# V projection of a cross-attention and FFN kernel: five fp32r products in place of two fp32 products

### Which function is being tuned?

```python
q = x @ Wq                                   # x: 2048 x 256, layer-normed
k, v = jnp.split(context @ Wkv, 2, axis=-1)  # context: 1601 x 192, k and v: 1601 x 1024
k = jnp.concatenate([nk, k], axis=2)         # nk, nv: null_kv[0], null_kv[1] for each head
v = jnp.concatenate([nv, v], axis=2)
sim = jnp.einsum('bhid,bhjd->bhij', q * sqrt_scale, k * sqrt_scale)
attn = jax.nn.softmax(jnp.where(full_mask, sim, max_neg), axis=-1)
out = jnp.einsum('bhij,bhjd->bhid', attn, v)
out = out.transpose(0, 2, 1, 3).reshape(b, -1, INNER) @ Wout
```

### Which lines change?

The context (turned over) and the V weights are each split in a high part (a copy to fp32r by ScalarE) and a low part (the difference, by VectorE). Rows 0 to 127 of the contraction take three products: high x high, low x high, high x low. The remaining 64 rows are stacked in one operand `c1`, high in partitions 0 to 63 and low in 64 to 127, against `whi[1]` and `wlo[1]`, whose weights stand twice, one copy in each half of the partitions: two products. New P jobs of the head do the splitting, before each K job. The 7 V parts that stood between the K jobs, and 10 more, now stand behind the last K job. The layer-norm statistics of the last two quarters of x, and the normalising of the last three, move on VectorE behind the last K job. The null value is no longer a row of the weights: two transfers copy it to the scratch, and the store of its tile leaves its row out, in two transfers.

```diff
-V_BESIDE_K = [0, 2, 2, 3]
+V_FIRST = 17
+V_CUT = 6 * P
+PARTS = {0: [("T1", 0), ("T3", 0)], 1: [("W", 0)], 2: [("W", 1)], 3: [("T1", 1), ("T3", 1)]}
...
     for c in range(4):
-        order += [("K", c)] + [next(values) for _ in range(V_BESIDE_K[c])]
+        order += [("P",) + part for part in PARTS[c]] + [("K", c)]
+    order += [next(values) for _ in range(V_FIRST)]
...
-            sp.dma_start(wv1[0:CDIM - P, :], wkv[P:CDIM, INNER:2 * INNER]).then_inc(ld_wv, 16)
+            for r in range(2):
+                sp.dma_start(wv1[rows(r), :], wkv[P:CDIM, INNER:2 * INNER]).then_inc(ld_wv, 16)
...
+            for g in range(2):
+                sp.dma_start(v_dram[:, NULL_ROW, NULL_TILE, rows(g)],
+                             null_kv[1:2, :].broadcast_to([PAIRS, HD])).then_inc(v_null, 16)
...
+            def high_part(what, r):
+
+                cols = slice(V_CUT, KPAD) if r else slice(0, V_CUT)
+                if what == "W":
+                    act.wait_ge(ld_wv, 48)
+                    act.activation(whi[r][:, :], (wv1 if r else wv0)[:, :], ACT.Copy).then_inc(v_hi, 1)
+                elif what == "T1":
+                    act.wait_ge(tr_free, CT_N)
+                    act.activation(chi0[:, cols], cT0[:, cols], ACT.Copy).then_inc(v_hi, 1)
+                else:
+                    act.activation(c1[rows(0), cols], cT1[rows(0), cols], ACT.Copy).then_inc(v_hi, 1)
...
+            def low_part(what, r):
+
+                dve.wait_ge(v_hi, next(low_parts))
+                cols = slice(V_CUT, KPAD) if r else slice(0, V_CUT)
+                if what == "W":
+                    dve.tensor_tensor(wlo[r][:, :], (wv1 if r else wv0)[:, :], whi[r][:, :].bitcast(F32), ALU.subtract).then_inc(v_lo, 1)
+                elif what == "T1":
+                    dve.tensor_tensor(clo0[:, cols], cT0[:, cols], chi0[:, cols].bitcast(F32), ALU.subtract).then_inc(v_lo, 1)
+                else:
+                    dve.tensor_tensor(c1[rows(1), cols], cT1[rows(0), cols], c1[rows(0), cols].bitcast(F32), ALU.subtract).then_inc(v_lo, 1)
...
-            normalise(1)
-            beside_k = {0: lambda: statistics(2), 1: lambda: statistics(3), 2: lambda: normalise(2), 3: lambda: normalise(3)}
             for j, job in HEAD:
                 if job[0] == "K":
                     rest_of_keys(job[1], j, None)
-                    beside_k[job[1]]()
+                    if job[1] == 3:
+                        statistics(2)
+                        statistics(3)
+                        for c in range(1, 4):
+                            normalise(c)
+                elif job[0] == "P":
+                    low_part(*job[1:])
...
-                    pe.matmul(ps_v[h % 2], cT0[:, keys], wv0[:, cols], start=True, stop=False)
+                    pe.matmul(ps_v[h % 2], chi0[:, keys], whi[0][:, cols], start=True, stop=False)
+                    pe.matmul(ps_v[h % 2], clo0[:, keys], whi[0][:, cols], start=False, stop=False)
+                    pe.matmul(ps_v[h % 2], chi0[:, keys], wlo[0][:, cols], start=False, stop=False)
                 else:
-                    pe.matmul(ps_v[h % 2], cT1[:, keys], wv1[:, cols], start=False, stop=True).then_inc(vh_made, 1)
+                    pe.matmul(ps_v[h % 2], c1[:, keys], whi[1][:, cols], start=False, stop=False)
+                    pe.matmul(ps_v[h % 2], c1[:, keys], wlo[1][:, cols], start=False, stop=True).then_inc(vh_made, 1)
```

More of the change, by code:

```diff
@@ L147, in plan_head @@
     for job in order:
-        if job[0] in ("CT", "XT", "V"):
+        if job[0] in ("CT", "XT", "V", "P"):
             out.append((None, job))
@@ L321, in xattn_ffn_kernel @@
         wv0 = sb("wv0", [P, INNER], region="head")
-        wv1 = sb("wv1", [C1, INNER], region="head")
+        wv1 = sb("wv1", [P, INNER], region="head")
         vsb = [sb(f"vsb{r}", [P, INNER], region="head") for r in range(2)]
@@ L361, in xattn_ffn_kernel @@
         fT = [sb(f"fT{m}", [P, QW], region="shift") for m in range(DC)]
+        at["parts"] = end_all
+        chi0, clo0, c1 = [sb(name, [P, KPAD], F32R, region="parts") for name in ("chi0", "clo0", "c1")]
+        assert at["parts"] <= at["odd"]
+        at["parts"] = at["odd"] + FF * 4
+        whi = [sb(f"whi{r}", [P, INNER], F32R, region="parts") for r in range(2)]
+        wlo = [sb(f"wlo{r}", [P, INNER], F32R, region="parts") for r in range(2)]
+        assert at["parts"] <= at["late"]
         acc_odd = sb("acc_odd", [P, 2, QW], region="odd")
@@ L399, in xattn_ffn_kernel @@
         ld_mask, ld_x, ld_g = sem("ld_mask"), [sem(f"ld_x{c}") for c in range(4)], sem("ld_g")
-        ld_wv, ld_null_k, ld_null_v = sem("ld_wv"), sem("ld_null_k"), sem("ld_null_v")
+        ld_wv, ld_null_k = sem("ld_wv"), sem("ld_null_k")
         init = sem("init")
+        v_hi, v_lo, v_null, v_rest = sem("v_hi"), sem("v_lo"), sem("v_null"), sem("v_rest")
         ld_gn, gT_made, gcol_made = sem("ld_gn"), sem("gT_made"), sem("gcol_made")
@@ L541, in _ @@
             load_x(1)
-            sp.dma_start(wv1[row + 1:row + 2, :].rearrange("a (h d) -> a h d", h=HEADS),
-                         null_kv[1:2, :].unsqueeze(1).broadcast_to([1, HEADS, HD])).then_inc(ld_null_v, 16)
             sp.dma_start(wv0[:, :], wkv[0:P, INNER:2 * INNER]).then_inc(ld_wv, 16)
-            sp.dma_start(wv1[0:CDIM - P, :], wkv[P:CDIM, INNER:2 * INNER]).then_inc(ld_wv, 16)
+            for r in range(2):
+                sp.dma_start(wv1[rows(r), :], wkv[P:CDIM, INNER:2 * INNER]).then_inc(ld_wv, 16)
             load_x(2)
@@ L552, in store_v @@
                 sp.wait_ge(vh_free, 2 * (kt + 1))
-                sp.dma_start(v_dram[:, :, kt, :].rearrange("r p d -> p r d"),
-                             vsb[kt % 2][:, :].rearrange("p (r d) -> p r d", d=P)).then_inc(v_stored[kt % 2], 16)
+                keys = slice(0, NULL_ROW if kt == NULL_TILE else P)
+                sp.dma_start(v_dram[:, keys, kt, :].rearrange("r p d -> p r d"),
+                             vsb[kt % 2][keys, :].rearrange("p (r d) -> p r d", d=P)).then_inc(v_stored[kt % 2], 16)
+                if kt == NULL_TILE:
+                    sp.dma_start(v_dram[:, NULL_ROW + 1:P, kt, :].rearrange("r p d -> p r d"),
+                                 vsb[kt % 2][NULL_ROW + 1:P, :].rearrange("p (r d) -> p r d", d=P)).then_inc(v_rest, 16)
             def store_shift(n, qb):
@@ L611, in _ @@
                 sp.wait_ge(v_stored[r], 16 * ((KT + 1 - r) // 2))
+            sp.wait_ge(v_rest, 16)
+            sp.wait_ge(v_null, 32)
             sp.dma_start(vp[0][:, :, :], v_dram[0]).then_inc(v_loaded[0], 16)
@@ L703, in _ @@
             gp.wait_ge(clear_ctx, 2)
-            gp.memset(wv1[CDIM - P:C1, :], 0.0).then_inc(init, 1)
+            gp.sem_inc(init, 1)
             for u in range(2):
@@ L873, in _ @@
                         root()
+                elif job[0] == "P":
+                    high_part(*job[1:])
                 elif job[0] == "XT":
@@ L884, in _ @@
                         evac_v(job[1])
+                        if job[1] in (2, 4):
+                            root()
                 elif job[0] != "SA":
                     spare(0, n, ("MX", 0, 0) if job[0] == "MX" else (job[0], 0, job[1]), None)
-                    if job in (("K", 1), ("K", 2)):
-                        root()
                     if job == ("K", 3):
@@ L1176, in statistics_of_block_0 @@
                 dve.sem_inc(x_free, 1)
+            low_parts = iter(range(1, 7))
+            def low_part(what, r):
[7 more added lines that the diff above has]
+                    dve.tensor_tensor(c1[rows(1), cols], cT1[rows(0), cols], c1[rows(0), cols].bitcast(F32), ALU.subtract).then_inc(v_lo, 1)
             statistics(0)
@@ L1383, in project_v @@
                     if h == 0:
-                        pe.wait_ge(ld_wv, 32)
-                        pe.wait_ge(ld_null_v, 16)
+                        pe.wait_ge(v_lo, 4)
+                    if h == 2 * (V_CUT // P):
+                        pe.wait_ge(v_lo, 6)
                     if h >= 2:
                         pe.wait_ge(vh_free, h - 1)
-                    pe.matmul(ps_v[h % 2], cT0[:, keys], wv0[:, cols], start=True, stop=False)
-                else:
-                    pe.matmul(ps_v[h % 2], cT1[:, keys], wv1[:, cols], start=False, stop=True).then_inc(vh_made, 1)
+                    pe.matmul(ps_v[h % 2], chi0[:, keys], whi[0][:, cols], start=True, stop=False)
+                    pe.matmul(ps_v[h % 2], clo0[:, keys], whi[0][:, cols], start=False, stop=False)
+                    pe.matmul(ps_v[h % 2], chi0[:, keys], wlo[0][:, cols], start=False, stop=False)
+                else:
+                    pe.matmul(ps_v[h % 2], c1[:, keys], whi[1][:, cols], start=False, stop=False)
+                    pe.matmul(ps_v[h % 2], c1[:, keys], wlo[1][:, cols], start=False, stop=True).then_inc(vh_made, 1)
             def maxima(j, job, pair, ps):
@@ L1514, in _ @@
                     project_v(*job[1:])
+                elif job[0] == "P":
```

(1 more changed line is left out.)

### Where does the old version spend its time?

The page is one execution under the profiler, slowest core; times in us unless marked ns, Lnnn a source line. Parts: engine busy times, 40 slices in busy tenths (PEclk is TensorE's granted clock), DMA queues, the critical chain, the costliest instruction groups (busy, mean ns, idle before and its releaser), DMA issues.

```text
span 1309.1 us, 20514 instructions
## 1 busy us (share of the span) xinstructions
PE 1279.7 (98%) x7316; PEld 685.7 (52%) x7316; DVE 828.9 (63%) x1214; ACT 914.1 (70%) x1176; POOL 944.2 (72%) x480
## 2 busy tenths in 40 slices
PE   6999999999999999999999999999999989999998
PEld 3334444444444444444444444444444648787876
DVE  5456767666767666676667676666775675453532
ACT  3338889888878888898888788888888553414242
POOL 0008899999999999999999999999999731010100
PEclk9999999999999999999999999999999999999999
DMA  6242011200210121112102110211432110210000
GB/s 165 65 129 76 26 34 41 68 33 34 82 34 34 35 74 33 34 40 68 34 34 70 45 36 33 75 34 34 126 106 98 49 57 10 97 65 17 1 17 17
DMA packets 59735, 70.59 MB, mean 54 GB/s; under 512 B 14321, under 2 KB 42036, under 8 KB 59636
## 3 DMA queue, kind: packets, MB, share of 16 engines
q1 hardware_dynamic: 53780, 64.17, 15.2%
q10 hardware_dynamic: 5856, 5.11, 1.2%
HBM read 51.57 MB, written 17.69 MB: 53 GB/s over the span
## 4 chain that ended last, share of the span: by engine, by line
PE 93%; DVE 2%; ACT 2%; issue 1%; DMA 0%; SPq 0%; DVEq 0%; ACTq 0%
PE ps_ox L1548 28%; PE ps_s L1535 23%; PE ps_ox L1403 10%; PE ps_ox L1651 8%; PE ps_s L1651 4%; PE ps_ox L1463 4%; PE ps_s L1623 3%; PE ps_s L1388 2%; PE ps_ox L1452 2%; PE ps_ox L1454 2%; PE ps_s L1390 2%; PE ps_ox L1485 1%; PE ps_ox L1408 1%; PE ps_ox L1420 1%; ACT hf L1013 1%
## 5 line engine op out<-in xcount | busy, mean ns | idle before, releaser
L954 ACT ACTIVATE prob<-ps_s,keybias 128x1024 f32<-128x1024 f32 x416 | 440.9, 1110 | 115.7 <-PE ps_s L1535 115.3
L1548 PE MATMUL ps_ox<-prob,vp 128*64 128x512 f32 x1664 | 403.4, 605 | 0.0
L736 POOL TENSOR_TENSOR acc<-acc,prob 128x1024 f32<-128x1024 f32 x163 | 389.9, 2392 | 10.6 <-ACT prob L954 8.9
L1128 DVE TENSOR_REDUCE mxh<-ps_ox 128x2 f32<-128x1024 f32 x244 | 299.2, 1226 | 148.4 <-PE ps_ox L1403 145.2
L934 ACT ACTIVATE ps_s<-shift 128x512 f32<-128x512 f32 (+1 forms) x400 | 309.3, 814 | 0.0
L736 POOL TENSOR_TENSOR acc_odd<-acc_odd,prob 128x1024 f32<-128x1024 f32 x120 | 286.0, 2383 | 5.4 <-ACT prob L954 5.4
L1548 PEld LDWEIGHTS ps_ox<-prob,vp 128*64 128x64 f32 x1664 | 101.0, 136 | 189.6 <-issue 142.1
L1535 PE MATMUL ps_s<-qh,kh 64*128 64x512 f32 x832 | 174.5, 414 | 4.8 <-DVE ps_s L1233 2.9
L1403 PE MATMUL ps_ox<-kh,qh 64*128 64x512 f32 x746 | 170.9, 451 | 0.8 <-ACT vsb L848 0.7
L1233 DVE COPY ps_s<-shift 128x512 f32<-128x512 f32 (+1 forms) x216 | 155.8, 724 | 19.3 <-ACT prob L954 19.1
L1535 PE MATMUL ps_s<-ql,kh 64*128 64x512 f32 x832 | 166.7, 393 | 0.0
(11 more groups left out here) (166 smaller groups left out, 1417.0 us busy)
## 6 DMA issues: line engine op xcount, KB each, us to landing
shift<-m_scratch SPq DMA_DIRECT2D x32, 512.0 KB, 3.7
rb<-r_scratch SPq DMA_DIRECT2D x64, 128.0 KB, 2.9
o_scratch<-o_sb SPq DMA_DIRECT2D x32, 256.0 KB, 2.0
otb<-o_scratch SPq DMA_DIRECT2D x4, 2048.0 KB, 8.0
v_scratch<-vsb SPq DMA_DIRECT2D x13, 512.0 KB, 3.2
vp<-v_scratch SPq DMA_DIRECT2D x8, 832.0 KB, 5.1
xs<-in_x SPq DMA_DIRECT2D x4, 512.0 KB, 6.7
xres<-in_x ACTq DMA_DIRECT2D x1, 2048.0 KB, 8.1
```

Source lines behind the costliest of these rows:

```text
L736: gp.tensor_tensor(sum_to, terms[0], terms[1], ALU.add).then_inc(sums_p, 1)
L954: act.activation(prob[:, slot(u, s), :, :], ps_s[s % S_BUFS][:, :, :], ACT.Exp, bias=keybias[:, kt:kt + 1], scale=SCALE).then_inc(p_made, 1)
L1128: dve.reduce_max(mxh[:, :, i // MXF, i % MXF], ps[:, :, 0:MXW], AX.X).then_inc(x_free, 1)
L1548: last = pe.matmul(ps_o[qb % 2][rows(g), :], vp[u][:, kt, rows(g)], prob[:, slot(u, s), g, :], start=(kt == 0), stop=(kt == KT - 1))
```

### How fast was the old version?

| | before |
|---|---|
| time, median of 3 runs | 1311.0 us (1309.39 to 1314.98) |
| profiled execution | 1310.91 us, span 1309.1 us |
| busy PE / PEld | 1279.7 us (98%) / 685.7 us (52%) |
| busy DVE / ACT / POOL | 828.9 us (63%) / 914.1 us (70%) / 944.2 us (72%) |
| chain that ended last, share of PE | 93% |
| granted TensorE clock, mean | 0.996 of full speed |

### What happened to the run time?

New time over old: 0.9955, so close to no change.

| | before | after |
|---|---|---|
| time, median | 1311.0 us (7 runs) | 1305.58 us (7 runs, 1304.49 to 1307.29) |
| ratio of after to before | | 0.9955, 95% interval 0.9943 to 0.9968 |
| span of the profiled execution | 1309.1 us | 1304.7 us |
| first scores of pair 0 | 97.06 us | 87.22 us |
| first products of probabilities with V | 104.05 us | 100.22 us |

The kernel became 5.4 us faster, 0.45%. The two lower rows show where to look: at the first scores the change had won 9.84 us, and 13 us later only 3.83 us of it were left.

What follows compares the result with a forecast made beforehand. The prediction took TensorE to bound the head, up to the first scores at 97.06 us. Its terms, -10 + 2 + 5.5 + 8.6 + about 1, gave 7 us gained: 1303.7 us, range 1299 to 1308.5.

Steps and rivals of the forecast that it cites:

- the likelier case: Whole kernel: faster by over 0.5%, chance 0.52, against 0.41 for within 0.5% and 0.07 for slower by over 0.5%.
- V's cost of 1.15 us a half tile in place of some 2: Head, V projection: five fp32r matmuls, 0.23 us apart, make about 1.15 us a half; 26 halves 30 us, not 52.
- each takes its full 3.1 us: Head, key projection: without 7 V parts keys end near 27.4 us; 17 V parts follow, queries start near 38, 10 later.
- The splitting on ScalarE and VectorE fits beside them.: Head, key projection: the splitting work on ScalarE and VectorE fits beside the keys, which end near 27.4 us.
- The stage of the queries: a gain of 2 us.: Head, queries: V there shrinks by 6 us, but queries wait for ScalarE's copies; 21 us instead of 23.1.
- Maxima: VectorE sets the pace, near 29 us in place of 34.6.: Head, 23 maxima jobs: TensorE needs 1.0 us a job, VectorE's maximum 1226 ns; a gain of 5.5 us.
- the 1 us that the prediction added: Head, end of maxima stage: about 1 us gained because the last V part ends before the last maximum.
- The tail of V behind the last maximum, 8.6 us, goes: End of head: ten V parts, 8.6 us from 85.68, go; table load and seeds, 2.8 us, stay.
- Behind the head the change touches nothing, so what it gains there should reach the end nearly whole.: After the first scores: nothing is touched, so the head's gain of 7 us should reach the kernel's end nearly whole.
- The rival: short gaps in the maxima stage bring TensorE the lower clock: Maxima stage: jobs of 2.0 us, 46 us instead of 34.6, kernel near 1321 us; slower by over 0.5% given 0.07.

### Why the prediction held, and which of its steps did not

The prediction was 1303.7 us, 7.3 us faster; measured were 1305.58 us, 5.4 us faster. At 0.45% the gain stayed just short of the 0.5% that the prediction held to be the likelier case. That the number came near is in part luck: the head gained 2.8 us more than forecast, most of its gain was lost just behind it, and 2.7 us of the 4.4 us between the two profiled spans arose in the last pair, where nothing was forecast. The main cause of the gain is what was forecast: V's five fp32r products take 1.14 us of TensorE for a half tile where the two fp32 ones took 1.7 to 2.1, in the head, the stretch before the first pair, in which TensorE was the bottleneck. With the fp32 products put back into the new order of jobs, the kernel took 1316.88 us, 11.3 us more. The main cause of the gain's being only 5.4 us is a store: tile 12 of V, now stored in transfers of 65 and 62 rows to leave out the row of the null value, took 8.8 us from issue to landing in its second part, where the whole tile had taken 3.2. With those rows stored in pieces of 64, 1, 14 and 48, and nothing else changed, the kernel took 1299.8 us, 10.1 us less than the kernel before on the same chip.

By the stages of the head:

- **V's cost of 1.15 us a half tile in place of some 2.** Right: 1.14 us, from fp32r products that start every 0.23 us.
- **"each takes its full 3.1 us": without V between them the four K jobs (a quarter of the first pair's keys each) would end near 27.4 us, and after V's 17 parts in one piece the queries start near 38.** Wrong, a term mis-sized. In the trace of before, eight matmul calls of one K job stand as two entries of the chain, 1.4 to 1.6 us together, and the 3.1 us belong to two K jobs. V's one piece started at 23.43 us. It took 11.3 us, not 10 to 10.5: ScalarE's copies waited 1.9 us for earlier stores to free their buffers and 1.2 us for the layer-norm statistics, which VectorE now takes behind the last K job. The queries started at 34.7 us, so this stage cost 6.7 us against before, not 10.
- **"The splitting on ScalarE and VectorE fits beside them."** Not quite: TensorE waited 0.81 and 0.25 us before the last two K jobs for VectorE, which had the low parts to make between the jobs.
- **The stage of the queries: a gain of 2 us.** 21.4 us in place of 23.1, a gain of 1.7: here TensorE waits for ScalarE's copies.
- **Maxima: VectorE sets the pace, near 29 us in place of 34.6.** Right. From 56.12 to 84.45 us, where the last V part ends, the stage took 28.3 us; this contains the 1 us that the prediction added for the last V part's ending before the last maximum. The 22 large maxima had 1.5 us of idle time among them. VectorE sets the pace here (1226 ns a maximum), so TensorE's saving beyond it buys nothing.
- **The tail of V behind the last maximum, 8.6 us, goes; the 2.8 us of table load and seeds stay.** Right: 2.77 us before, 2.75 us after.

The sum at the first scores is -6.7 + 1.7 + 6.3 + 8.6 = 9.9 us, and 9.84 us were measured, where the prediction had 7.

- **"Behind the head the change touches nothing, so what it gains there should reach the end nearly whole."** This is the step that failed. The change did touch what stands behind the head: the store of V's last tile, behind which the first products with V wait. Before, they started 6.99 us after the first scores (97.06 to 104.05); after, 13.0 us (87.22 to 100.22). That took 6.0 of the 9.84 us. The clock took more: TensorE, busy for 0.42 of 5.6 us, was granted 0.50 of its clock, the 1.2 GHz level, and its first eight products with V took 3.68 us in place of 1.87. Of the lead of 9.84 us 2.1 were left after them. With the split store and the copy of the null value put into the kernel before by themselves the time rose by 5.8 us, which is the price of this step as measured alone; the changed kernel with a faster store took 4.9 to 5.8 us less (4.7 to 5.3 us when each run is set against its own runs of the kernel before).

  Not all that was lost behind the head is the store's. With tile 12 stored whole, which took TensorE's wait for V away, the first eight products with V still took 3.07 us, as from 92 to 95 us TensorE was granted 0.50 of its clock though it was busy all the time. With the four pieces the lead was 10.45 us at the first scores and 7.6 us behind these products. So the stretch between the two costs more than in the kernel before even without the slow store, which the prediction had not priced either; what keeps the clock low for longer there was not tried.

  That the number of rows is what makes the second transfer slow is shown by one row: with 63 rows (252 KB in place of 248) in the same second transfer the kernel took 1300.11 us. That run left the copy of the null value out, which costs nothing that shows: the run with four pieces kept it and took 1299.8 us. During the transfer of 62 rows the DMA engines were busy for 0.1 of their time and moved 42 to 45 GB/s; during that of 63 rows 0.5 to 0.7 and mostly 150 to 205 GB/s. The Trainium skill (DMA: Bandwidth & Descriptors, section Why a DMA increments its semaphore by 16 and not by 1) says that the engines' number is the largest one up to 16 that divides the slowest dimension of both sides; the traces agree with its 13, 2 and 9 engines for 65, 62 and 63 rows, in the share of 0.1 for 62 rows and in the packets under 512 B: the whole tile has 16 of them, 65 and 62 rows together 15, 65 and 63 rows 22.

- **The rival: short gaps in the maxima stage bring TensorE the lower clock, and a job of 1.0 us becomes 2.0 us.** It did not come: the granted clock was 1.00 from 56.1 to 84.5 us.

One thing stays open. In the middle of the kernel the profiled execution of after was 1.7 to 1.8 us ahead at each load of V, while its span was 4.4 us shorter and the medians differ by 5.4. The difference arises in the last pair: there TensorE's first block of 32 products with the output weights took 8.83 us in the kernel before, behind a gap of 1.55 us at a granted clock of 0.83, and 7.14 us after, behind 0.09 us. The 2 MB load that it waits for landed in 9.2 us before and in 7.7 us after. All five other runs, the two slower ones too, show 7.14 us. Whether the shifted times of the transfers bring this or one execution happens to differ from another was not tried, so 2.7 us of the 4.4 us have no shown cause.

### What carries over to other kernels?

Follow every buffer that a change touches to the wait that it ends, even where the change looks like bookkeeping: nearly half of what this one could bring (4.7 of 10.1 us, each against its own runs of the kernel before) hung on the shape of one 512 KB store. When a transfer is cut, choose the row counts with the engines in mind, and read the DMA share and GB/s of the stretch: 0.1 with 45 GB/s means few engines, not little work. And once TensorE's part of a stage falls under another engine's (here 1226 ns of VectorE for each maximum), price the stage by that engine.

### What did the runs show of the hardware that was not expected?

- One row decided over 4 us: 62 rows of 4 KB landed 8.8 us after their issue and 63 rows within 4.5 us. By the packets under 512 B, 2 engines took part in the slow transfer, and its 42 to 45 GB/s are about 22 GB/s for each of the two; the whole tile of 128 rows ran at 285 to 294 GB/s, 18 GB/s for each of 16.
- The lower clock outlasted the pause: with the whole store TensorE was busy for all of the 3 us from 92 to 95 us, at a granted clock of 0.50.
- Four small transfers of 64, 1, 14 and 48 rows were done 5.1 us after the first issue; two of 65 and 62 rows took 9.3 us for the same tile.
- fp32r products with 128 rows of contraction start every 0.23 us, as do pairs with 64 rows each: the full height costs nothing more.
- A V part in fp32 cost 0.86 us in a row of its own kind in the kernel before, and 1.05 us between maxima jobs. With the two fp32 products put into the new order it was the other way about: each part cost 1.05 us in such a row, and between maxima jobs the second part, 0.85 us, was the cheaper one. The second part there has 64 rows of contraction in place of 66; whether that is the reason was not tried.
